# Two layers of attention and feed-forward on one core: a weight fold with one buffer per pair and 128-column products, and expert routing that scatters whole rows

**Profile.** The page is one execution under the profiler, slowest core; times in us unless marked ns, Lnnn a source line. Parts: engine busy times, 40 slices in busy tenths (PEclk is TensorE's granted clock), DMA queues, the critical chain, the costliest instruction groups (busy, mean ns, idle before and its releaser), DMA issues.

```text
span 752.9 us, 14509 instructions
## 1 busy us (share of the span) xinstructions
PE 583.5 (77%) x4162; PEld 409.1 (54%) x4162; DVE 476.3 (63%) x1366; ACT 406.0 (54%) x1096; POOL 382.9 (51%) x494
## 2 busy tenths in 40 slices
PE   4997599999999999785376787237778777878886
PEld 3886477778777777455143343124344443434554
DVE  4215447777887777545142333358888888868996
ACT  1432656666567666425122222116778777867886
POOL 6001002666676666657477777575544553224441
PEclk9999789999999999886577768758999999999999
DMA  9569900000000000002489998642222200000001
GB/s 303 157 200 288 363 9 17 18 17 25 23 16 17 25 23 16 17 25 91 130 215 251 258 246 195 114 143 78 76 79 69 73 23 21 1 1 16 28 29 42
DMA packets 52217, 70.33 MB, mean 93 GB/s; under 512 B 10768, under 2 KB 38736, under 8 KB 52048
## 3 DMA queue, kind: packets, MB, share of 16 engines
q1 hardware_dynamic: 41936, 60.31, 25.4%
q0 software_dynamic: 10240, 9.52, 7.4%
HBM read 49.01 MB, written 20.79 MB: 93 GB/s over the span
## 4 chain that ended last, share of the span: by engine, by line
issue 30%; PE 22%; POOL 19%; DVE 15%; DMA 10%; ACT 2%; DVEq 1%; POOLq 1%; SPq 1%; ACTq 0%
POOL slots L1618 13%; DMA summed<-OS,SI 5%; DVE nm L1137 4%; DMA XG<-routed,GI 3%; PE PS L483 2%; PE PS L707 2%; PE PS L406 2%; PE PS L740 2%; PE PS L428 2%; POOL summed L1678 2%; PE PS L725 2%; PE PS L633 1%; PE PS L437 1%; ACT P L1392 1%; PE PS L395 1%
## 5 line engine op out<-in xcount | busy, mean ns | idle before, releaser
L1618 POOL DMA_INDIRECT slots<-tok,where x128 | 136.2, 1064 | 38.7 <-issue 38.7
L1392 ACT ACTIVATE P<-PS,nmx 128x128 f32<-128x128 f32 x256 | 91.1, 381 | 17.4 <-DVE nmx L960 17.4
L1137 DVE TENSOR_REDUCE nm<-PS 128x8 f32<-128x1024 f32 x64 | 77.6, 1217 | 3.8 <-PE PS L707 3.3
L1503 ACT ACTIVATE P<-PS 128x512 f32<-128x512 f32 x128 | 72.6, 598 | 11.5 <-PE PS L725 9.1
L483 PE MATMUL PS<-xnT,NV 128*128 128x128 f32 x512 | 66.4, 293 | 8.2 <-ACT xnT L1376 8.2
L483 PEld LDWEIGHTS PS<-xnT,NV 128*128 128x128 f32 x512 | 65.3, 209 | 10.1 <-ACT xnT L1376 9.0
L534 PE MATMUL PS<-NV,MID 128*128 128x256 f32 x256 | 61.5, 385 | 0.0
L1678 POOL DMA_INDIRECT summed<-OS,SI x32 | 50.7, 1586 | 20.1 <-issue 11.5
L725 PE MATMUL PS<-WOW 120*128 120x512 bf16 x128 | 47.5, 393 | 14.0 <-ACT P L1503 10.9
L1604 POOL TENSOR_TENSOR rstd<-veps,negroot 128x1 f32<-128x1 f32 x48 | 29.5, 614 | 55.8 <-DVE veps L935 36.4
L1392 ACT ACTIVATION_READ_ACCUMULATOR P<-PS,nmx 128x1 f32 x256 | 56.2, 220 | 0.0
(11 more groups left out here) (202 smaller groups left out, 1386.8 us busy)
## 6 DMA issues: line engine op xcount, KB each, us to landing
NV<-summed SPq DMA_DIRECT2D x32, 256.0 KB, 3.1
WOW<-wgu SPq DMA_DIRECT2D x20, 384.0 KB, 4.4
FAB<-fold_a SPq DMA_DIRECT2D x8, 576.0 KB, 3.9
FAB<-wgu SPq DMA_DIRECT2D x12, 384.0 KB, 4.4
summed<-YS SPq DMA_DIRECT2D x1, 4224.0 KB, 29.4
WOW<-wd SPq DMA_DIRECT2D x20, 192.0 KB, 5.2
FAB<-fold_b SPq DMA_DIRECT2D x8, 384.0 KB, 3.5
WOW<-turned SPq DMA_DIRECT2D x16, 192.0 KB, 2.4
```

The lines of the kernel that those rows point to most:

```text
L1137: nc.vector.tensor_reduce(nm[:, j * 8:j * 8 + 8], PS[:, j % 2 * 2:j % 2 * 2 + 2, :].rearrange("p a (k t) -> p (a k) t", t=128), AX.X, ALU. ...
L1392: ins = nc.scalar.activation(P[:, u, h, :], bank[h // 4][:, (h % 4) * 128:(h % 4) * 128 + 128], ACT.Exp, bias=nmx[:, u, h:h + 1], accum_ou ...
L1503: nc.scalar.activation(PE1[:, kv, :], bank[4 + kv % 2], ACT.Exp, scale=SCALE1).then_inc(e_ready, 1)
L1618: nc.gpsimd.indirect_dma_start(slots, bass.IndirectOffsetOnAxis(ap=where[:, u, k:k + 1], axis=0), tok[:, u, :], None, bounds_check=E * CAP ...
```

**Old kernel.**

| what | value |
|---|---|
| median of 3 runs | 753.48 us (752.93 to 754.89) |
| profiled execution, its own time | 754.88 us |
| its span | 752.9 us |
| busy share of PE, DVE, ACT, POOL | 77%, 63%, 54%, 51% |
| fold, 11 to 66 us | PE busy 51.73 us of 55.00 |
| one attention turn, 166.00 to 181.10 us | PE busy 14.24 us, DVE 11.61, ACT 9.80, POOL 10.28; DMA share 0.07 |
| 345 to 374 us | PE busy 12.19 us of 29.00, granted clock 0.62 |
| experts, 374 to 484 us | PE busy 79.39 us of 110.00, POOL 79.07, granted clock 0.76, DMA share 0.87 |
| second attention, 484 to 680 us | DVE busy 153.95 us of 196.00 |
| HBM | 49.01 MB read, 20.79 MB written |

**Reference program.**

```python
# block 1: latent attention, 16 heads, scores through folded weights
q_r = (((xn @ Wq.T) -> heads) @ w_kc_q) @ W_qr
k_r = rope(ctx) @ W_kr
x += concat_heads(softmax(q_r @ k_r.T) @ rope(ctx) @ w_kc_kv.T) @ Wo.T
# block 2: mixture of experts, 64 experts of width 96, top 8, 64 slots per expert
w, sel = top_k(softmax(xn @ gate_w.T), 8);  w /= sum(w)
slot = running count of the tokens sent to the expert, in token order; dropped from 64 on
x += sum over chosen experts of w * (silu(xin @ wg[e]) * (xin @ wu[e])) @ wd[e]
# block 3: grouped attention, 32 query heads, 8 key heads of width 8, keys = values = ctx
# block 4: gated feed-forward of width 832; weights rounded to -1, 0, 1 by their mean size,
#          activations rounded to 8 bits by the largest of each row
```

**Patch.**

- Fold: all weights of a pair arrive in one transfer of 1984 numbers a partition, eight buffers, none refilled. The block-diagonal key matrix comes ready from DRAM (DVE built it before). The products A2 and N are computed 128 columns wide with the unneeded quarter blocks dropped at the read. The context transposes run in the last turns of the fold, four batches each.
- The quantising of the last feed-forward's weights moves from the fold into the first attention.
- Routing: a slot is a row of 321 numbers (256 normed values, 64 weights, the token number). GpSimd scatters the whole rows straight to the slots in DRAM (eight indirect DMAs a batch as before, four row buffers instead of two). A pair's rows are then one plain DMA from SP; `routed`, the index read-back and the gathers are gone. The table that is cleared ahead has 128 x 32 x 321 numbers.
- Expert weights: 18 rooms. Three are filled early, the other 15 from the end of the first attention on, and 14 of the rooms are filled a second time, each once `down` of its earlier pair has ended. The loops over pairs on PE and SP are unrolled; attention loops have four turns a pass instead of two.
- Keys of the second attention are staged in four buffers instead of sixteen.

```diff
-NW = 8
-WOWN = NW - 3
+NW = 18
+WOWN = 5
+NFAB = 3
+AGAIN = 7
+FOLD = 2 * D + 2 * DC + 2 * D + 512 + CQ + 128
+XT = XW + 1
...
+        FW = [FAB[:, p * FOLD:(p + 1) * FOLD] for p in range(2)]
+        FW += [wide[:, p * FOLD:(p + 1) * FOLD] for p in range(2)]
+        FW += [MID[:, 3072:3072 + FOLD]]
+        FW += [WOW[:, p * FOLD:(p + 1) * FOLD] for p in range(3)]
...
+            sp.wait_ge(w_ready, 1)
+            for r in range(NFAB, NFAB + 4):
+                weights_in(r)
+            sp.wait_ge(pT_psum, 4 * B)
+            sp.wait_ge(att_psum, B)
             for b in range(B):
                 sp.wait_ge(kt_staged[b % 2], b // 2 + 1)
-                sp.dma_start(turned[b], KTS[b // 8][0:KR1, b % 8, :]).then_inc(kt_stored, 16)
-            sp.wait_ge(scattered[0], B // 2 * 8 * 16)
-            sp.wait_ge(scattered[1], B // 2 * 8 * 16)
-            sp.dma_start(GI[:, :], slots.rearrange("(s n) o -> s (n o)", s=128)).then_inc(gi_ready, 16)
...
+                sp.dma_start(turned[b], KTS[0:KR1, b % 4, :]).then_inc(kt_stored[b % 4], 16)
+                if b % 4 == 3:
+                    weights_in(7 + b // 4)
+            for r in range(11, 14):
+                weights_in(r)
+            def rows_in(j):
+                sp.dma_start(XG[:, j % RING, :], slots[:, j:j + 1, :].rearrange("p o w -> p (o w)")
+                             ).then_inc(ring_in[j % RING], 16)
+            for r in range(4):
+                sp.wait_ge(scattered[r], B // 4 * 8 * 16)
+            for j in range(RING):
+                rows_in(j)
+            sp.wait_ge(kt_psum, B)
+            for r in range(14, NW):
+                weights_in(r)
+            for j in range(NPE):
+                if j + RING < NPE:
+                    sp.wait_ge(xg_psum, j + 1)
+                    sp.wait_ge(h_ready, j + 1)
+                    rows_in(j + RING)
+                if j + NW < NPE:
+                    sp.wait_ge(down_psum, j + 1)
+                    weights_in(j + NW)
...
-                        last = mm(bank[2 + u][:, h * 64:h * 64 + 64],
-                                  FB[0:KC, u, (c * 2 + h) * 128:(c * 2 + h) * 128 + 128],
-                                  A1[:, u, c, h * 64:h * 64 + 64], start=(c == 0), stop=(c == 1))
+                        at = 1152 + (c * 2 + h) * 128
+                        last = mm(bank[2 + u][:, h * 128:h * 128 + 128], FW[p][0:KC, at:at + 128],
+                                  A1[:, u, c, :], start=(c == 0), stop=(c == 1))
...
-                        last = mm(bank[4 + u][:, c * 128 + h * 64:c * 128 + h * 64 + 64],
-                                  FA[:, u, h * 256 + c * 128:h * 256 + c * 128 + 128], A2[:, u, h, :],
-                                  start=True, stop=True)
+                        last = mm(bank[4 + u][:, (c * 2 + h) * 128:(c * 2 + h) * 128 + 128],
+                                  FW[p][:, h * 256 + c * 128:h * 256 + c * 128 + 128],
+                                  A2[:, u, :, :].rearrange("p h d -> p (h d)"), start=True, stop=True)
...
-                        slots, bass.IndirectOffsetOnAxis(ap=where[:, u, k:k + 1], axis=0), tok[:, u, :], None,
-                        bounds_check=E * CAP - 1, oob_is_err=False).then_inc(scattered[u], 16)
+                        sent, bass.IndirectOffsetOnAxis(ap=where[:, r, k:k + 1], axis=0), XR[:, r, :], None,
+                        bounds_check=E * CAP - 1, oob_is_err=False).then_inc(scattered[r], 16)
...
             for j in range(NPE):
-                if j + RING < NPE:
-                    gather(j + RING)
                 add(j)
...
+            weight_sums(0)
+            attend(2, 0)
+            weight_sums(3)
+            act.sem_inc(wsum_ready, 1)
+            for b in range(3, 5):
+                attend(b, b % 2)
+            weights_rounded(0)
+            attend(5, 1)
+            weights_rounded(3).then_inc(wround_ready, 1)
```

More of the change, by code:

```diff
@@ L65, in leave, with build @@
         self.base, self.n = self.before + times * self.per, 0
-def build(nc, x, ctx, fold_a, fold_b, gate_t, wgu, wd, w1, w2, consts, out):
+def build(nc, x, ctx, fold, gate_t, wgu, wd, w1, w2, consts, out):
     es = ExitStack()
@@ L177, in build @@
         KT = ring[:, 2 * nq:2 * nq + 4 * nk].rearrange("p (u k t) -> p u k t", u=4, k=KV)
-        KTS = [half.bitcast(bf16).rearrange("p (b n) -> p b n", b=B // 2) for half in (wide, NV[:, :])]
+        KTS = KKA[:, :, :].rearrange("p b l -> p (b l)").bitcast(bf16).rearrange("p (r n) -> p r n", r=4)
         turned = nc.dram_tensor("turned", (B, KR1, nk), bf16, kind="Internal").ap()
@@ L211, in build @@
         ld_const = sem("ld_const"); ld_x = sem("ld_x"); ld_x2 = sem("ld_x2"); ld_ctx = sem("ld_ctx")
-        ld_fa = [sem("ld_fa0"), sem("ld_fa1")]; ld_fb = [sem("ld_fb0"), sem("ld_fb1")]
+        ld_f = [sem(f"ld_f{p}") for p in range(NP0)]
         dve_own = sem("dve_own"); act_own = sem("act_own"); pool_own = sem("pool_own")
@@ L289, in _, with fold_in @@
         def _(sp):
+            def fold_in(p):
+                sp.dma_start(FW[p], fold[p]).then_inc(ld_f[p], 16)
+            fold_in(0)
             sp.dma_start(CO[:, :], consts).then_inc(ld_const, 16)
+            fold_in(1)
             sp.dma_start(CT[:, :, :], ctx.rearrange("b s c -> s b c")).then_inc(ld_ctx, 16)
-            for p in range(2):
-                sp.dma_start(FA[:, p, :], fold_a[p]).then_inc(ld_fa[p], 16)
-                sp.dma_start(FB[:, p, :], fold_b[p]).then_inc(ld_fb[p], 16)
+            for p in range(2, NP0 - 2):
+                fold_in(p)
+            sp.dma_start(X[:, 0:4, :], x[0:4].rearrange("b s d -> s b d")).then_inc(ld_x, 16)
+            for p in range(NP0 - 2, NP0):
+                fold_in(p)
+            sp.dma_start(GT[:, :, :], gate_t).then_inc(ld_gate, 16)
+            sp.dma_start(X[:, 4:B, :], x[4:B].rearrange("b s d -> s b d")).then_inc(ld_x2, 16)
             sp.wait_ge(w2_cleared, 1)
@@ L300, in _, with weights_in @@
                 sp.dma_start(W2F[0:rows, t * D:t * D + D], w2[t * 128:t * 128 + rows, :]).then_inc(ld_w12, 16)
[L302 to L321, removed]
+            def weights_in(j):
+                if j < NW:
+                    signal = ld_rooms[[first <= j < end for first, end in groups].index(True)]
+                else:
+                    signal = ld_again[(j - NW) % AGAIN]
+                    if j >= NW + AGAIN:
+                        sp.wait_ge(signal, (j - NW) // AGAIN * 32)
+                sp.dma_start(WGU[j % NW], wgu[j]).then_inc(signal, 16)
+                sp.dma_start(WD[j % NW], wd[j]).then_inc(signal, 16)
+            slots = sent.rearrange("(s n) w -> s n w", s=128)
+            sp.wait_ge(blank_ready, 1)
+            sp.dma_start(slots, XG[:, 0:1, :].to_broadcast([128, NPE, XT])).then_inc(cleared, 16)
+            sp.wait_ge(fold_n, NP0)
+            for r in range(NFAB):
+                weights_in(r)
             sp.wait_ge(zero_ready, 1)
@@ L361, in keys_in @@
                 since(sp, e_ready, b * KV - 24)
-                sp.dma_start(KT[0:KR1, b % 4, :, :].rearrange("p k t -> p (k t)"), turned[b]).then_inc(kt_in[b % 4], 16)
-            sp.wait_ge(kt_stored, B * 16)
+                sp.dma_start(KT[0:KR1, b % 4, :, :].rearrange("p k t -> p (k t)"), turned[b]).then_inc(ring_in[b % 4], 16)
+            for r in range(4):
+                sp.wait_ge(kt_stored[r], B // 4 * 16)
             sp.wait_ge(os_ready, NPE)
@@ L431, in fold_n_of, with keys_of @@
                 last.then_inc(fold_n, 1)
-            def keys_of(p, u):
-                for k in range(2):
+            def keys_of(k, u):
+                pe.wait_ge(fold_a1_out, min(NP0, k + NP0 - 2))
+                for n in range(4):
                     for par in range(2):
-                        last = mm(bank[2 + u][64 * par:64 * par + 64, 256 + k * 128:384 + k * 128],
-                                  KR[:, 2 * p + k, :], identf, start=True, stop=True)
+                        last = mm(bank[u][64 * par:64 * par + 64, n * 128:n * 128 + 128],
+                                  KR[:, 4 * k + n, :], identf, start=True, stop=True)
@@ L439, in keys_of, with fold_turn @@
                 last.then_inc(kk_psum, 1)
-            def fold(p, u):
+            def fold_turn(p, u):
                 if p > 0:
                     fold_n_of(p - 1, 1 - u)
-                    if p == 1:
-                        pe.wait_ge(kr_ready, 1)
-                    keys_of(p - 1, 1 - u)
+                if p == NP0 - 3:
+                    pe.wait_ge(ld_const, 16)
+                    pe.wait_ge(kr_ready, 1)
+                if p >= NP0 - 3:
+                    keys_of(p - NP0 + 3, u)
+                if p < NP0 - 1:
+                    since(pe, kka_ready, p - NP0 + 3)
+                    fold_a1_of(p + 1, 1 - u)
@@ L448, in fold @@
                 if p < NP0:
+                    fold_a2_of(p, u)
                     fold_v_of(p, u)
-                    fold_a2_of(p, u)
-                if p < NP0 - 1:
```

(183 more changed lines are left out.)

239 lines of the change are left out of this document (93 added, 146 removed).

**Forecast.** The prediction took TensorE to bound the fold and attention, and GpSimd's gathers and adds the experts. Fold, attention, transition and experts summed as 753.5 - 14 + 5 + 4 - 10 = 738.5 us; predicted 738 us, range 722 to 751.

**Effect.** New time over old: 0.964, so faster.

The kernel after takes 726.27 us (median of 4 runs, 723.92 to 727.13) against 753.2 us for the kernel before (4 runs, 751.39 to 754.89): ratio 0.964, 95% interval 0.9617 to 0.9662. The forecast was 738 us. The profiled execution after took 723.92 us, its span is 722.1 us.

What follows compares the result with a forecast made beforehand.

Steps and rivals of the forecast that it cites:

- Fold, forecast -14 us: Weight fold, paced by TensorE: 128-wide products save 11 us over all pairs, block copy and a hop dropped 3 us.
- 1.05 us for 8 records: Weight fold: each widened product expected at the key transposes' 1.05 us, against 1.90 and 1.60 us; about 1.4 us less a pair.
- The 3 us for the block copy and the hop at the start: Start of the weight fold: dropping the block copy and one hop should give 3 us more.
- Attention, forecast +5 us: First attention: quantising the last FFN's weights now runs inside it on ScalarE and VectorE, charged 5 us.
- Larger scattered rows cost GpSimd nothing: Attention: TensorE busy 14.24 of a 15.10 us turn, so GpSimd's scatters are not the limit; larger rows cost nothing.
- Transition, forecast +4 us: Between attention and experts: index read and launch go, but first rows queue behind eleven pairs of weights and keys; 4 us net.
- Experts, forecast -10 us: Experts: the gather leaves GpSimd and waits for rows go, saving 10 us over 32 pairs.
- the forecast 2.9 us: Experts: expected time a pair after the change, about 2.9 us against 3.2.
- the 3.13 us that the prediction called a limit: Experts: TensorE's time for a pair at the low clock, named the next limit with the landing of the adds.
- The strongest way to slower: Experts: weight traffic delays first rows 15 us, adds stay at 3.2 us a pair; 757 us, chance of slower 0.07.

**Why the time fell by 27 us where 15 were forecast.**

The main cause of the measured outcome is the weight fold: the first attention's queries start at 40.78 us instead of 67.31, 26.5 of the 30.8 us between the two spans. It is two things together. First, with the 128-column products TensorE ran the fold at its upper clock level from about 12 us on, where it had stayed at the lower one. Put alone into the kernel before, they moved the queries to 51.86 us and the time from 752.2 to 739.31 us. Second, the eight buffers, the ready-made block matrix and the later key transposes: alone (products at 64 columns) they moved the queries only to 61.67 us, and that kernel took 749.28 us in the median, 23 us more than the kernel after (one of its four executions took 737.25 us). With the quick products they are worth 11.1 us, as two buffers' refills of 4 to 5 us are then in the chain of waits.

- **Fold, forecast -14 us, measured -26.5 us.** This is the step that failed, in size and in mechanism. The prediction took 1.05 us for 8 records from the key transposes, whose weights are 64 wide, and put it on products whose weights are 128 wide. At the lower level such records cost far more: 2.02 us for 8 of them on 128 columns, and 1.97 us on 64, in a kernel where both stand side by side ahead of the rise. By these rows the widening would have saved nothing at that level. The widened products did come to 1.06 to 1.09 us, but by luck: TensorE's pace had doubled. The key transposes themselves went from 131 to 64 ns a record, and A1 (4 records, 1.11 us to 0.60) and V (1.07 us to 0.65) gained although the change did not touch their shapes, which the prediction gave no gain. Over eight pairs and 64 key records that is about 11 us, an estimate from these durations, and close to what the forecast lacks. The 3 us for the block copy and the hop at the start were too few: with everything but the width the queries came 5.6 us earlier.
- **What could have warned.** The trace shows a granted clock of 1.00 for the fold, and the prediction did not ask whether that was so. A record on 128 columns takes 272 to 275 ns in the attention at 156 us, and 421 ns at a granted clock of 0.50 in the experts (387.00 to 390.20 us). In the fold before it takes 421 ns under a granted clock of 1.00.
- **The level as the cause, not width as such.** With 64-column products and, in each turn, eight extra matmul records that nothing reads, the level rose at 17 us in the trace: the same V product fell from 1.12 to 0.65 us. That kernel took 736.68 us, 12.6 less than the median without them. Before the change PE was busy for 51.73 of 55.00 us of the fold, with the buffers alone for 50.85 of 51.00 us, and the level did not rise. With the whole change A2 took 1.92 us in the first turn and 1.06 us in the second. The Trainium skill, "TensorE: Matmul & The Clock Gate", section "What's actually happening", says that the lower level is the default and activity releases it; the first turn after agrees, but the two long busy folds do not, and there the measurement decides. The same page, section "Seeing it yourself", warns that the clock events in a trace have been seen to be unreliable; here they read 1.00 over folds at either level, so the measured durations decide.
- **Attention, forecast +5 us, measured +0.2.** The quantising does lengthen its turns: from the fourth to the tenth batch's queries it is 95.02 us instead of 91.43, so 3.6 us for six turns. Two things that the forecast did not have gave it back. The first two turns took 24.16 instead of 25.74 us, as the first batch's query product still ran at the upper level (32 records in 3.81 us instead of 5.54). And from the last batch's queries to the last place matmul it is 48.5 us instead of 50.7, which was not traced to a cause. Larger scattered rows cost GpSimd nothing, as forecast: 1056 ns for one instead of 1064.
- **Transition, forecast +4 us, measured +7.5 (+9.1 in a second profile of the kernel after).** The mechanism was right, the size short. From the last scatter's issue to the first expert matmul it was 9.0 us before (361.99 to 371.02) and 18.2 after (335.72 to 353.93): the rows are issued at 345.87 us behind keys and weights and land 8.1 us later. The two other orders that were run did not get the loss back. With the first rows ahead of seven pairs of weights the first expert matmul came 11 us earlier, and yet the kernel took 732.55 us against 726.62, because the fifth pair's rows then kept PE waiting for 20 us. With the first rows ahead of the keys and of those weights it took 738.59 us.
- **Experts, forecast -10 us, measured -11.1 (-9.5 in the second profile).** Right in size: 3.36 us a pair became 3.00. But the forecast 2.9 us is a mean of two stages. While the DMA share is 1.06, adds land in 7.2 us and a pair takes 3.80; later they land in 3.9 us and a pair takes 2.56. There the granted clock is 0.87; the 3.13 us that the prediction called a limit were taken at 0.50.
- Routing and rooms together are therefore worth little. From the last routed batch to the last add it was 139.39 us before and 135.80 and 138.96 us in two executions of the kernel after: 0.4 to 3.6 us. The kernel before with only the wide products takes 138.97 us there. What the gather's leaving GpSimd gains among the experts is largely lost ahead of them, where the DMA share is 0.90 (318 to 357 us) and was 0.45 (345 to 374 us). That fits the weight traffic of 29 pairs, but no run loads fewer.
- The strongest way to slower, rows held back by 15 us with adds at 3.2 us a pair, did not come about: the rows were held back by 9 us. By the prediction's own terms it gives 753.5 - 14 + 5 + 15 = 759.5 us and not 757.

Not settled: what exactly in the fold's activity raises the level (the runs vary columns and records together), why one of four executions with the 64-column products took 737.25 us, and whether an order of rows and weights that was not run would shorten the transition.

**What to carry to other kernels.**

Check TensorE's level by the duration of one matmul shape in two stages, not by the granted clock alone. Where a stage is busy throughout and its matmuls take 421 ns instead of 273, ask what would raise the level before shortening anything: here even matmuls that nothing reads seem to have paid. Compare matmul costs only at the same weight width, column count and level. Where a stage fills the DMA engines, as here at a share of 1.06, starting its first item earlier gained nothing, because the items behind it could not follow: sum the bytes before reordering a queue.

**What the runs showed of the hardware that was not expected.**

- TensorE stayed at the lower level through a whole fold with PE busy almost without a gap: 421 ns records from 14.9 to 56.5 us in the kernel before (PE busy 51.73 of 55.00 us), and up to 59.9 us with the new buffers and 64-column products (50.85 of 51.00 us).
- The granted clock read 1.00 in these stretches.
- Eight records with 128 weight columns take 1.10 us on 64 columns and 1.11 us on 128 at the upper level, 1.97 and 2.02 us at the lower: the columns beyond 64 are nearly free.
- GpSimd's scatter of rows of 1,284 bytes takes 1,056 ns, of 4 bytes 1,064 ns; what it moves does not show on GpSimd, and the DMA share in the attention rises only from 0.07 to 0.17. The kernel after writes 44.38 MB to HBM instead of 20.79.
